# The end of a three-stage decoder layer: sums read by chain, and GpSimd's part of the last normalization moved to ScalarE and VectorE

## The chip, the cores and the metric

The kernel runs on one core of a Trainium2 chip. The metric is the device time of one execution in microseconds. Before the change three runs took 337.52, 337.79 and 339.3 us, so the median is 337.79 us. A profile of one execution is used for everything that is said of single instructions.

## What is computed

The input x holds 4 sequences of 256 tokens with 256 features. Three blocks follow each other, each as `x = layernorm(x + block(x))`:

- self-attention with rotary positions, in which a softmax part and a linear part (a memory of elu features) are mixed by a gate for each of the 16 heads;
- cross-attention to 64 context rows, with an RMS norm ahead and a gate behind;
- a mixture of experts: a router picks 8 of 64 experts for each token, each expert takes at most 64 tokens (capacity), computes `(silu(x wg) * (x wu)) wd` with an inner width of 96, and the results are added to their tokens with the router's weights.

```
w, sel = top_k(softmax(x @ gate_w.T), 8);  w = w / sum(w)
h      = silu(inp @ wg[e]) * (inp @ wu[e]);   out = h @ wd[e]
y[tok] += out[eid, slot] * w * valid
x      = layernorm(x + y)          # (x - mean) / sqrt(var + 1e-5)
```

The change concerns only the last two of these lines: adding up what the experts gave, and the last layer norm.

## The kernel before, in words

All of it is written by hand as one instruction stream for each engine, with a semaphore for each dependency. The first 220 us or so are the attention parts, batch by batch. Then come the experts, in 32 pairs (`PAIRS`): rows of a pair's tokens are gathered from DRAM (`xin_d`), turned, multiplied by the gate and up weights, gated, turned again and multiplied by the down weights. PE, DVE and ACT work on three pairs at once.

The results of a pair (128 rows of 256) leave in one of two ways. The first 29 pairs (`SCATTERED`) are added into DRAM by GpSimd, called POOL in the profile: an indirect DMA with an add (`scatter`, line 656). Successive scatters must not race, so there are three accumulators `acc_d[0..2]` (`CHAINS`), and pair p goes to chain p % 3, behind the scatter of p - 3. The chains thus close in the order 2 (pair 26), 0 (pair 27), 1 (pair 28). In an accumulator each token has two rows, one for each expert of the pair, so six rows of 256 have to be added for a token. Chain 0 also holds x itself. The last 3 pairs (`SUMMED`) are not scattered: ACT builds matrices of which token belongs to which row (`distance`, `membership`, lines 919 and 927), and PE multiplies them with the pair's results into PSUM (`summed`, line 2034), three f32 products for a tile of 128 tokens.

The end then works through 8 tiles (`TILES`) of 128 tokens:

- SP waits for all three chains (line 500) and issues 24 loads of 256 KB, tile by tile and in a tile chain by chain, into `fin` (line 503). `fin` lies over weights that are no longer needed.
- DVE adds three halves to three halves in one instruction of 768 elements (`halves_added`, line 1427), then two of the three results (`two_added`, line 1431).
- PE adds the two arrays that are left into the tile's PSUM bank by products with the identity (`sums_added`, line 2046). Five tiles of `summed` run ahead of the first `sums_added` (`AHEAD_OF_SUMS`), the others in between.
- DVE takes the statistics and the moments from PSUM (`row_stats`, `row_moments`, lines 1435 and 1439).
- POOL computes (var + 1e-5) ** -0.5 in two instructions of one element a partition (lines 671 and 673).
- DVE computes the shift, -mean times that (`row_shift`, line 1443), two rounds after the tile's halves.
- ACT writes total * scale + shift (line 948), and SP stores the tile (line 507).

```
for t in range(TILES):
    pool.wait_ge(S["fstat"], 2 * t + 2)
    nc.gpsimd.tensor_scalar(frstd[:, t:t + 1], fmv[:, t, 1:2], 1e-5, None, ALU.add)
    pool.wait_ge(S["frstd"], 2 * t + 1)
    nc.gpsimd.tensor_tensor(frstd[:, t:t + 1], frstd[:, t:t + 1], mhalf[:, 0:1], ALU.pow)
```

DVE's order of rounds is `halves_added(i)`, `two_added(i)`, `row_stats(i-1)`, `row_moments(i-1)`, `row_shift(i-2)`. In an expert round ACT's last copy out of PSUM is `outputs_moved` (line 912). PE's products go through one helper, line 1464, so its groups are told apart by their tiles: those with `gu_sb<-xp_t` operands at the end are `summed`, those with `early,con` are `sums_added`. An f32 product appears as two records. Line 82 is where the program's frame is opened, and the closing instructions of every engine carry it.

## Time and profile before

| | |
|---|---|
| median of three runs | 337.79 us (337.52 to 339.3) |
| span of the profiled execution | 337.0 us (336.96 with two digits) |
| span below the median of the runs | 0.83 us |
| busy: PE, DVE, POOL, ACT | 286.0, 232.2, 163.7, 146.2 us |
| mean granted clock of PE | 0.980 of full speed |
| last scatter starts | 301.93 us |
| loads of the sums issued from | 305.91 us |
| first halves added at | 311.57 us |
| last ACT work ends | 331.91 us |

The profile follows one execution. Each engine has a timeline of its instructions; a name with q (SPq, POOLq) is the engine's sequencer or queue, for what isn't arithmetic: issues, waits, closing. `out<-in` names tiles of the kernel; `early` is the buffer in which `fin` and the small arrays of the last norm lie. "Idle before" is what the engine waited, and the name behind the arrow is what released it. The clock is a share of PE's full 2.4 GHz. The span reaches from the first instruction to the last, the closing ones included. The profile names no time of its own for the execution besides its span.

### The profile page before, as it was taken

Reading aid. Unit: us, or ns where it says so; the run is one execution under the profiler, and the core shown is the slowest. Engines: PE = TensorE matmul, PEld = TensorE weight load, DVE = VectorE, ACT = ScalarE, POOL = GpSimd, SP = SyncE. Lnnn points to the kernel's source line nnn. Section 1 sums busy time; section 2 is a strip of 40 time slices with the busy share of each in tenths; the row PEclk is TensorE's granted clock in tenths of the full one; section 3 lists DMA queues with packets and bytes.
Section 4 is the critical chain, followed back from the end, with each engine's and each line's share of the span. In section 5 each row is a group of like instructions: output and inputs, shape, how many; then the busy total and the mean of one; then the engine's idle time right before and its main releaser. Section 6 shows DMA issues by size and latency. Waiting matters only on the chain.

```text
span 337.0 us, 5868 instructions
## 1 busy us (share of the span) xinstructions
PE 286.0 (85%) x1960; PEld 182.9 (54%) x1960; DVE 232.2 (69%) x538; ACT 146.2 (43%) x264; POOL 163.7 (49%) x176
## 2 busy tenths in 40 slices
PE   8687889899879998889979887779999999984860
PEld 4474545667558666476646554345555444453740
DVE  0749764598966999778891767768777687620792
ACT  3620584237944259652496326201343347730022
POOL 2003022500272655735647267877765588780382
PEclk9999999999999999999999999999999999999696
DMA  6779915499996231537813399578699977566971
GB/s 246 251 211 322 287 27 164 136 289 340 385 305 169 90 119 59 165 110 238 329 73 118 91 265 321 130 194 232 190 216 307 285 140 99 65 79 181 379 266 62
DMA packets 46975, 66.82 MB, mean 198 GB/s; under 512 B 5949, under 2 KB 32828, under 8 KB 46946
## 3 DMA queue, kind: packets, MB, share of 16 engines
q1 hardware_dynamic: 38976, 56.85, 54.1%
q0 software_dynamic: 7248, 9.07, 13.5%
q10 hardware_dynamic: 722, 0.53, 0.5%
q8 instruction: 16, 0.26, 0.3%
q14 instruction: 13, 0.11, 0.1%
HBM read 37.04 MB, written 28.36 MB: 194 GB/s over the span
## 4 chain that ended last, share of the span: by engine, by line
PE 36%; DVE 21%; issue 13%; DMA 11%; ACT 8%; POOL 6%; SPq 2%; POOLq 0%; ACTq 0%; DVEq 0%
PE O L1464 12%; PE M L1464 11%; DMA acc_d<-xp_t,idx_out 8%; DVE nmax L1033 7%; PE SB L1464 6%; PE SA L1464 3%; POOL xin_d L567 3%; DMA middle<-router 2%; ACT probs L703 2%; POOL acc_d L662 2%; DMA early<-acc_d 1%; PE O L1989 1%; ACT early L703 1%; DVE xp L1026 1%; DVE early L1429 1%
## 5 line engine op out<-in xcount | busy, mean ns | idle before, releaser
L567 POOL DMA_INDIRECT xin_d<-row,idx_slot x48 | 47.5, 989 | 26.5 <-issue 12.6
L662 POOL DMA_INDIRECT acc_d<-xp_t,idx_out x29 | 44.8, 1546 | 17.5 <-ACT xp_t L917 6.3
L1464 PE MATMUL M<-middle 128*128 128x256 f32 (+3 forms) x144 | 27.1, 369 | 5.1 <-DMA middle<-router 1.8
L1464 PEld LDWEIGHTS M<-middle 128*128 128x128 f32 (+1 forms) x144 | 19.4, 189 | 12.4 <-issue 6.3
L1464 PE MATMUL M<-ones_sq 128*128 128x512 bf16 x89 | 24.9, 404 | 1.4 <-POOL mhalf L517 1.4
L621 POOL TENSOR_TENSOR early<-early 128x1024 f32<-128x1024 f32 x3 | 6.4, 2145 | 38.2 <-ACT early L713 38.1
L1464 PE MATMUL SA<-early 96*128 96x256 bf16 (+1 forms) x128 | 19.4, 274 | 3.2 <-DVE nmax L1033 1.8
L1464 PE MATMUL SB<-early 96*128 96x256 bf16 (+1 forms) x128 | 19.3, 273 | 2.5 <-DVE middle L979 0.6
L1033 DVE TENSOR_REDUCE nmax<-SB 128x4 f32<-128x1024 f32 x16 | 19.5, 1217 | 2.5 <-PE SB L1464 2.5
L1033 DVE TENSOR_REDUCE nmax<-SA 128x4 f32<-128x1024 f32 x16 | 19.4, 1214 | 2.3 <-PE SA L1464 2.3
L1464 PE MATMUL O<-middle,early 128*128 128x256 f32 (+1 forms) x96 | 20.1, 355 | 0.8 <-DVE middle L1073 0.6
L904 ACT ACTIVATE xp<-M 128x96 f32<-128x96 f32 x32 | 7.9, 248 | 27.3 <-PE M L1464 27.3
L1464 PEld LDWEIGHTS O<-middle,early 128*128 128x128 f32 x96 | 16.1, 194 | 4.4 <-DVE middle L1073 1.6
L580 POOL DMA_INDIRECT xin_d<-att_f,idx_last x16 | 15.6, 977 | 5.4 <-issue 4.3
L1464 PEld LDWEIGHTS SA<-early 96*128 96x128 bf16 (+1 forms) x128 | 10.9, 97 | 12.9 <-DVE nmax L1033 5.5
L1429 DVE TENSOR_TENSOR early<-early 128x768 f32<-128x768 f32 x8 | 7.6, 950 | 14.6 <-DMA early<-acc_d 14.6
L1378 DVE COPY xp_t<-O 128x256 f32<-128x256 f32 x32 | 13.6, 424 | 4.1 <-PE O L1989 3.3
L1464 PEld LDWEIGHTS SB<-early 96*128 96x128 bf16 (+1 forms) x128 | 11.6, 97 | 8.6 <-issue 2.9
L1382 DVE SCALAR_TENSOR_TENSOR xp<-xp,M 128x96 f32<-128x96 f32 x32 | 8.1, 252 | 11.5 <-ACT xp L904 11.4
L793 ACT ACTIVATE early<-SB 32x1024 bf16<-32x1024 bf16 x8 | 7.7, 1004 | 15.0 <-PE SB L1564 15.0
L1464 PE MATMUL O<-early 128*32 128x256 f32 (+1 forms) x160 | 13.2, 365 | 1.1 <-ACT early L838 0.8
L671 POOL TENSOR_SCALAR early<-early 128x1 f32<-128x1 f32 x8 | 6.3, 787 | 15.1 <-DVE early L1441 15.1
(304 smaller groups left out, 685.7 us busy)
## 6 DMA issues: line engine op xcount, KB each, us to landing
acc_d<-zeros SPq DMA_DIRECT2D x3, 2176.0 KB, 17.6
early<-acc_d SPq DMA_DIRECT2D x24, 256.0 KB, 6.1
early<-early SPq DMA_DIRECT2D x46, 128.0 KB
xin_d<-zeros SPq DMA_DIRECT2D x1, 5136.0 KB, 19.3
early<-wgu SPq DMA_DIRECT2D x12, 384.0 KB, 8.1
middle<-wgu SPq DMA_DIRECT2D x12, 384.0 KB, 7.0
probs<-xin_d SPq DMA_DIRECT2D x20, 160.5 KB, 3.7
gu_sb<-wgu SPq DMA_DIRECT2D x8, 384.0 KB, 7.1
```

The costliest lines, as they stand in the source:

```text
L567: nc.gpsimd.indirect_dma_start(xin_d, bass.IndirectOffsetOnAxis(ap=idx[:, t, k:k + 1], axis=0), rows[:, t, 0:ROW], None, bounds_check=SLOT ...
L580: nc.gpsimd.indirect_dma_start(xin_d, bass.IndirectOffsetOnAxis(ap=idx_last[:, t, k:k + 1], axis=0), row_last[:, t, 0:ROW], None, bounds_c ...
L621: nc.gpsimd.tensor_tensor(rest[:], qk[:], parts[:, :, 0], ALU.subtract).then_inc(S["rest_r"], 1)
L662: nc.gpsimd.indirect_dma_start(acc_d[p % CHAINS], bass.IndirectOffsetOnAxis(ap=idx_out[:, p:p + 1], axis=0), yw[:, p % YRING, :], None, bo ...
L703: nc.scalar.activation(probs_of(g).rearrange("p a k t -> p (a k t)"), slot[g % 2][:], ACT.Exp, scale=HD ** -0.5).then_inc(S["s2_exp"], 1)
L793: nc.scalar.activation(q_op[SPLIT_ROWS:P, 4 * i:4 * i + 4], SB[0:32, 0:512].bitcast(BF16)[:, 0:T].unsqueeze(1).broadcast_to([32, 4, T]), A ...
L904: nc.scalar.activation(htanh[:, p % 2, :], M[:, p % 2, 0:INNER], ACT.Tanh, scale=0.5).then_inc(S["htanh"], 1)
L1033: nc.vector.tensor_reduce(nmax[:, 2 * g:2 * g + 2, :].rearrange("p h t -> p (h t)"), slot[g % 2][:].rearrange("p (n k) -> p n k", k=T), AX ...
L1378: nc.vector.tensor_copy(xin[:, p % 2].rearrange("p c s -> p (c s)"), O[:, p % 2, 0:D]).then_inc(S["xin"], 1)
L1382: nc.vector.scalar_tensor_tensor(hgate[:, p % 2, :], htanh[:, p % 2, :], 1.0, M[:, p % 2, 0:INNER], ALU.add, ALU.mult).then_inc(S["hgate"], 1)
L1429: nc.vector.tensor_tensor(fin[:, t, 0:3], fin[:, t, 0:3], fin[:, t, 3:6], ALU.add).then_inc(S["fpair"], 1)
L1464: return nc.tensor.matmul(o, l, r, start=start, stop=stop)
```

## The change

SP waits for the first chain to close alone (chain 2) and then reads its sums for four tiles at once, by two loads of 1 MB, into the places 4 and 5 of `fin`. After that it waits for the two other chains and reads them tile by tile, 16 loads of 256 KB, into places 0 to 3. DVE joins the halves of the first chain in two instructions of 1024 elements (`first_joined`), ahead of the rounds; `halves_added` takes 512 elements, `two_added` is gone. PE does `summed` for all eight tiles first and then adds three arrays for a tile instead of two. POOL has no work left behind the last scatter: ACT takes the root of the variance with `Sqrt` and a bias column of 1e-5 (`row_deviation`), DVE the reciprocal ahead of the shift. ACT asks for the root of tile i ahead of the normalization of tile i - 1. One `Sqrt` on the bias column runs ahead of the tiles. The places in the semaphores' list change with it.

```diff
...
@@ -56,7 +56,9 @@
...
-AHEAD_OF_SUMS = 5
+FIRST_CLOSED = SCATTERED % CHAINS
+LAST_CLOSED = tuple(c for c in range(CHAINS) if c != FIRST_CLOSED)
+FOUR = 4
...
@@ -155,6 +157,7 @@
         rstd = nrm[:, 0]
         shift = sb("shift", [P, 3, NT])
         mean_of = sb("mean_of", [P, P])
+        eps_col = sb("eps_col", [P, 1])
         maskr = sb("maskr", [1, B, MEM], U8)
         maskc = sb("maskc", [P, B], U8)
         maskf = sb("maskf", [P, B])
@@ -245,12 +248,17 @@
             return S["gu"][n % RING], 32 * (n // RING + 1)
 
 
+        def first_sums(q):
+
+            weights_in, count = loaded(MID_FROM + q * LATE_GRP)
+            return weights_in, count + 16
+
         ACCS = 2 * CHAINS
         fin = early[:, 0:TILES * ACCS * D].rearrange("p (t f d) -> p t f d", t=TILES, f=ACCS)
-        flat = early[:, TILES * ACCS * D:TILES * (ACCS * D + 10)]
+        flat = early[:, TILES * ACCS * D:TILES * (ACCS * D + 11)]
         fstats = flat[:, 0:6 * TILES].rearrange("p (t s) -> p t s", t=TILES)
         fmv = flat[:, 6 * TILES:8 * TILES].rearrange("p (t s) -> p t s", t=TILES)
-        frstd, fshift = flat[:, 8 * TILES:9 * TILES], flat[:, 9 * TILES:10 * TILES]
+        frstd, fshift, fstd = (flat[:, (8 + i) * TILES:(9 + i) * TILES] for i in range(3))
         fin_base = [32 * len(range(t, PAIRS - LATE - MID, RING)) if t < RING else 0 for t in range(TILES)]
 
 
...
@@ -496,11 +504,16 @@
 
             sp.wait_ge(S["wd_mm"], RING + LATE)
             sp.wait_ge(S["gu"][0], fin_base[0])
-            for c in range(CHAINS):
+            sp.wait_ge(S["scat"][FIRST_CLOSED], 16 * len(range(FIRST_CLOSED, SCATTERED, CHAINS)))
+            for q in range(TILES // FOUR):
+                sp.dma_start(fin[:, q * FOUR:(q + 1) * FOUR, 4:6, :].rearrange("p t h d -> p t (h d)"),
+                             acc_d[FIRST_CLOSED][q * FOUR * 2 * P:(q + 1) * FOUR * 2 * P].rearrange("(t p h) d -> p t (h d)", p=P, h=2)
+                             ).then_inc(first_sums(q)[0], 16)
+            for c in LAST_CLOSED:
                 sp.wait_ge(S["scat"][c], 16 * len(range(c, SCATTERED, CHAINS)))
             for t in range(TILES):
-                for c in range(CHAINS):
-                    sp.dma_start(fin[:, t, 2 * c:2 * c + 2, :],
+                for i, c in enumerate(LAST_CLOSED):
+                    sp.dma_start(fin[:, t, 2 * i:2 * i + 2, :],
                                  acc_d[c].rearrange("(r h) d -> r h d", h=2)[t * P:(t + 1) * P]).then_inc(S["gu"][t], 16)
             for t in range(TILES):
                 sp.wait_ge(S["fout"], t + 1)
@@ -521,6 +534,7 @@
             nc.gpsimd.memset(ones_row[:], 1.0).then_inc(S["setup"], 1)
             nc.gpsimd.memset(sel_sum[:], 0.0).then_inc(S["setup"], 1)
             nc.gpsimd.memset(mean_of[:], 1.0 / D).then_inc(S["setup"], 1)
+            nc.gpsimd.memset(eps_col[:], 1e-5).then_inc(S["setup"], 1)
             pool.wait_ge(S["zeroed"], 1)
             pool.wait_ge(S["consts"], 16)
             nc.gpsimd.tensor_copy(zeros[:, D + E:ROW], con[:, CONST["dump"]]).then_inc(S["zeroed"], 1)
@@ -666,12 +680,6 @@
             for p in range(SCATTERED):
                 scatter(p)
 
-            for t in range(TILES):
-                pool.wait_ge(S["fstat"], 2 * t + 2)
-                nc.gpsimd.tensor_scalar(frstd[:, t:t + 1], fmv[:, t, 1:2], 1e-5, None, ALU.add).then_inc(S["frstd"], 1)
-                pool.wait_ge(S["frstd"], 2 * t + 1)
-                nc.gpsimd.tensor_tensor(frstd[:, t:t + 1], frstd[:, t:t + 1], mhalf[:, 0:1], ALU.pow).then_inc(S["frstd"], 1)
-
 
         @block.scalar
         def _(act):
@@ -942,11 +950,24 @@
                     else:
                         distance(j)
 
-            for t in range(TILES):
+            act.wait_ge(S["setup"], 8)
+            nc.scalar.activation(gate_tmp[:, 0:1], eps_col[:], ACT.Sqrt).then_inc(S["gates"], 1)
+
+            def row_deviation(t):
+                act.wait_ge(S["fstat"], 2 * t + 2)
+                nc.scalar.activation(fstd[:, t:t + 1], fmv[:, t, 1:2], ACT.Sqrt, bias=eps_col[:]).then_inc(S["fstd"], 1)
+
+            def row_normalized(t):
+                act.wait_ge(S["frstd"], t + 1)
                 act.wait_ge(S["fshift"], t + 1)
-                act.wait_ge(S["frstd"], 2 * t + 2)
                 nc.scalar.activation(fin[:, t, 0], total_of(t), ACT.Identity, scale=frstd[:, t:t + 1], bias=fshift[:, t:t + 1]
                                      ).then_inc(S["fout"], 1)
+
+            for i in range(TILES + 1):
+                if i < TILES:
+                    row_deviation(i)
+                if i >= 1:
+                    row_normalized(i - 1)
 
 
         @block.vector
@@ -1424,13 +1445,14 @@
                 if i >= 1:
                     inner_values(i - 1)
 
+            def first_joined(q):
+                dve.wait_ge(*first_sums(q))
+                tiles = slice(q * FOUR, (q + 1) * FOUR)
+                nc.vector.tensor_tensor(fin[:, tiles, 4], fin[:, tiles, 4], fin[:, tiles, 5], ALU.add).then_inc(S["fpair"], 1)
+
             def halves_added(t):
-                dve.wait_ge(S["gu"][t], fin_base[t] + 16 * CHAINS)
-                nc.vector.tensor_tensor(fin[:, t, 0:3], fin[:, t, 0:3], fin[:, t, 3:6], ALU.add).then_inc(S["fpair"], 1)
-
-            def two_added(t):
-                dve.wait_ge(S["fpair"], t + 1)
-                nc.vector.tensor_tensor(fin[:, t, 0], fin[:, t, 0], fin[:, t, 1], ALU.add).then_inc(S["fadd"], 1)
+                dve.wait_ge(S["gu"][t], fin_base[t] + 16 * len(LAST_CLOSED))
+                nc.vector.tensor_tensor(fin[:, t, 0:2], fin[:, t, 0:2], fin[:, t, 2:4], ALU.add).then_inc(S["fpair"], 1)
 
             def row_stats(t):
                 dve.wait_ge(S["total"], t + 1)
@@ -1441,15 +1463,18 @@
                 nc.vector.bn_aggr(fmv[:, t], fstats[:, t]).then_inc(S["fstat"], 1)
 
             def row_shift(t):
+                dve.wait_ge(S["fstd"], t + 1)
+                nc.vector.reciprocal(frstd[:, t:t + 1], fstd[:, t:t + 1]).then_inc(S["frstd"], 1)
                 dve.wait_ge(S["fstat"], 2 * t + 2)
-                dve.wait_ge(S["frstd"], 2 * t + 2)
+                dve.wait_ge(S["frstd"], t + 1)
                 nc.vector.tensor_scalar(fshift[:, t:t + 1], fmv[:, t, 0:1], frstd[:, t:t + 1], -1.0, ALU.mult, ALU.mult
                                         ).then_inc(S["fshift"], 1)
 
+            for q in range(TILES // FOUR):
+                first_joined(q)
             for i in range(TILES + 2):
                 if i < TILES:
                     halves_added(i)
-                    two_added(i)
                 if 1 <= i <= TILES:
                     row_stats(i - 1)
                     row_moments(i - 1)
@@ -2038,23 +2063,24 @@
                     pe.wait_ge(S["hid"], 2 * PAIRS)
                 if t == 4:
                     pe.wait_ge(S["hid_ev"], PAIRS)
+                    pe.wait_ge(S["yw"], PAIRS)
                 for j in range(SUMMED):
                     pe.wait_ge(S["belongs"], 2 * j + 2)
                     pe.wait_ge(S["yw"], SCATTERED + j + 1)
                     mm(total_of(t), belongs[:, j, t * P:(t + 1) * P], yw[:, (SCATTERED + j) % YRING, :], j == 0, False)
 
             def sums_added(t):
-                pe.wait_ge(S["fpair"], t + 1)
-                mm(total_of(t), ident, fin[:, t, 2], False, False)
-                pe.wait_ge(S["fadd"], t + 1)
-                mm(total_of(t), ident, fin[:, t, 0], False, True).then_inc(S["total"], 1)
-
-            for t in range(AHEAD_OF_SUMS):
+                pe.wait_ge(S["fpair"], t // FOUR + 1)
+                mm(total_of(t), ident, fin[:, t, 4], False, False)
+                pe.wait_ge(S["fpair"], TILES // FOUR + t + 1)
+                for h in range(2):
+                    m = mm(total_of(t), ident, fin[:, t, h], False, h == 1)
+                m.then_inc(S["total"], 1)
+
+            for t in range(TILES):
                 summed(t)
             for t in range(TILES):
                 sums_added(t)
-                if t + AHEAD_OF_SUMS < TILES:
-                    summed(t + AHEAD_OF_SUMS)
 
 
 def place_of(h):
```

## Rows read from the trace of the kernel before

**Rows 1.** The chain that ended last, 300 to 338 us: start us, us, what
```profile
306.76 4.79 DMA early<-acc_d
...
318.01 1.29 PE SB L1464 x6
...
331.35 0.56 ACT early L948
```

**Rows 2.** Closing instructions (line 82): count, duration ns min/median/max, first and last start us
```profile
L82 POOLq EVENT_SEMAPHORE  x2: 17/17/17, 336.8 to 336.9; - x2
...
L82 POOLq DRAIN  x1: 6338/6338/6338, 330.4 to 330.4; - x1
...
L82 SPq DRAIN  x1: 7/7/7, 333.8 to 333.8; - x1
```

**Rows 3.** Timeline, DVE, 311 to 330 us: start us, us, what
```profile
311.57 0.96 DVE L1429 TENSOR_TENSOR early<-early 128x768 f32<-128x768 f32 x1 [14.09 <-DMA early<-acc_d]
...
325.12 0.95 DVE L1429 TENSOR_TENSOR early<-early 128x768 f32<-128x768 f32 x1
326.10 0.42 DVE L1433 TENSOR_TENSOR early<-early 128x256 f32<-128x256 f32 x1
326.44 0.42 DVE L1437 BATCH_NORM_STATS2 early<-SA 128x6 f32<-128x256 f32 x1
326.90 0.18 DVE L1441 BATCH_NORM_AGGREGATE early<-early 128x2 f32<-128x6 f32 x1
327.06 0.21 DVE L1446 TENSOR_SCALAR early<-early 128x1 f32<-128x1 f32 x1
327.19 0.95 DVE L1429 TENSOR_TENSOR early<-early 128x768 f32<-128x768 f32 x1
```

**Rows 4.** Timeline, PE, 300 to 331 us
```profile
305.18 1.46 PE L1464 MATMUL SA<-xp_t,gu_sb 128*128 128x256 f32 x6
312.59 2.08 PE L1464 MATMUL O<-early,con 128*128 128x256 f32 x4 [5.95 <-DVE early L1429]
314.46 2.69 PE L1464 MATMUL SA<-xp_t,gu_sb 128*128 128x256 f32 x6
```

**Rows 5.** Windows: us, busy of PE, PEld, DVE, ACT, POOL, PE clock, DMA share, GB/s
```profile
307.00:313.00 6.00, 0.41 (x1) 0.41 (x2) 1.38 (x2) 0.00 (x0) 0.00 (x0) 0.76 0.92 292
313.00:325.00 12.00, 11.14 (x42) 8.85 (x41) 9.85 (x24) 1.69 (x3) 6.64 (x8) 0.84 1.05 390
310.00:310.50 0.50, 0.00 (x0) 0.00 (x0) 0.00 (x0) 0.00 (x0) 0.00 (x0) 0.61 0.80 258
316.50:317.00 0.50, 0.50 (x3) 0.35 (x3) 0.41 (x1) 0.00 (x0) 0.42 (x2) 0.56 1.06 410
```

**Rows 6.** Timeline, SP's queue, 300 to 338 us
```profile
305.91 12.24 SPq L503 DMA_DIRECT2D early<-acc_d  x24
```

**Rows 7.** Timeline, POOL, 299 to 338 us, the first and last of three scatters
```profile
298.21 1.56 POOL L662 DMA_INDIRECT acc_d<-xp_t,idx_out  x1 [0.30 <-issue]
...
301.93 1.54 POOL L662 DMA_INDIRECT acc_d<-xp_t,idx_out  x1 [0.30 <-issue]
```

**Rows 8.** DVE's reciprocal, line 1319: duration ns min/median/max
```profile
L1319 DVE RECIPROCAL tsum<-tsum x2: 155/156/156, 216.8 to 219.8; 128x1 f32<-128x1 f32 x2
```

**Rows 9.** POOL's first instruction for a tile, line 671
```profile
L671 POOL TENSOR_SCALAR early<-early x8: 221/970/1046, 315.7 to 330.1; 128x1 f32<-128x1 f32 x8
```

**Rows 10.** DMA issues in 296 to 298 us: KB each, median us to landing
```profile
acc_d<-xp_t,idx_out POOLq DMA_INDIRECT x2, 3.8
```

**Rows 11.** DMA in 257 to 259 us: packets with rate, and issues
```profile
DMA packets 352, 0.51 MB, mean 254 GB/s; under 512 B 40, under 2 KB 259, under 8 KB 351
...
acc_d<-xp_t,idx_out POOLq DMA_INDIRECT x2, 8.1
```

**Rows 12.** Groups of ACT, line 685
```profile
L685 ACT ACT_TABLE_LOAD  x1: 1283/1283/1283, 2.8 to 2.8; - x1
L685 ACT ACTIVATE gate_tmp<-par x1: 216/216/216, 5.7 to 5.7; 128x16 f32<-128x16 f32 x1
```

More of the change, by code:

```diff
@@ L317, in build @@
                   "hot", "sent_mm", "whole", "idx_out", "gt_mm", "xin", "gu_mm", "htanh",
-                  "hgate", "hid", "hid_mm", "hid_ev", "wd_mm", "yw", "fadd", "fpair", "fstat", "fshift",
-                  "frstd", "belongs", "total", "fout", "stored", "passed"):
+                  "hgate", "hid", "hid_mm", "hid_ev", "wd_mm", "yw", "fpair", "fstat", "fshift",
+                  "fstd", "frstd", "belongs", "total", "fout", "stored", "passed"):
             S[n] = ctx.enter_context(nc.semaphore(n))
```

## Prediction

> **What bounds the kernel now.** Only the end is touched, so I read the end. The chain that ended last [rows 1] has a load of the sums (4.79 us), then PE and DVE by turns, and its last ACT piece ends at 331.91. The span ends at 336.96. The rows of the closing instructions [rows 2] fill the 5.05 us between: SPq is through at 333.8, when the last store has landed, but POOLq has a DRAIN of 6338 ns that began at 330.4, behind POOL's last work, and so ends at 336.73; only then come the closing semaphores, at 336.8 to 336.9. POOL's drain sets the end, not the last store.
>
> Then the pace. DVE's timeline [rows 3] shows a round of 2.07 us (325.12 to 327.19) without a gap. From start to start: halves 0.98, two_added 0.34, stats 0.46, moments 0.16, shift 0.13. The first halves start at 311.57, the last at 327.19, 15.62 us for seven rounds: 14.49 of full rounds and 1.13 of early waits. Those are PE's: it stood 5.95 us until 312.59 [rows 4], its clock fell to half (1.2 GHz) in 310.0 to 310.5 and was back at 2.4 GHz from about 316.95 [rows 5], and six records took 2.69 us where the same six had taken 1.46 [rows 4].
>
> Last the transfers. SP issues 24 loads from 305.91, 0.51 us each [rows 6]. DMA moves 292 GB/s in 307 to 313 and 390 in 313 to 325 [rows 5]. A tile's three loads (0.79 MB) at 390 GB/s are 2.02 us, just DVE's round: two bounds lie on top of each other.
>
> **The change, part by part.**
>
> *POOL leaves the end.* Its last work becomes the scatter that ends at 303.47 [rows 7]. A drain of 6.34 us from there is over by 309.8, hidden by the sums. What is late next is the last store: SPq's drain at 333.8 is 1.89 us after the last ACT work, and 0.23 us lie between the end of POOL's drain and the span's. The 5.05 us behind ACT become 2.12: **-2.93 us**.
>
> *DVE's round.* Halves go from 768 to 512 elements. Rows 3 have 0.95 us for 768 and 0.42 for 256, so 1.035 ns an element and 0.69 us for 512; 0.61 from start to start, as an instruction that doesn't need its predecessor starts 0.08 before that ends (two_added and stats). two_added goes. The reciprocal takes 156 ns on 128x1 [rows 8], 0.19 with a follower that needs it. The round is 0.61 + 0.46 + 0.16 + 0.19 + 0.13 = 1.55 us. Seven are 10.85 instead of 15.62, the early waits gone too (PE, below): **-4.77 us**.
>
> With POOL gone, might DVE's own instructions get shorter? The halves took 0.96 us at 311.57, with POOL idle, and 0.95 later beside POOL's work [rows 3]; it was POOL's first instruction that went from 0.22 to 0.97 us, about one halves long [rows 9]. So nothing is taken. The Trainium skill (SBUF — State Buffer, "SBUF: two separate sides") states that a VectorE instruction with two SBUF inputs and a GpSimd one that reads SBUF exclude each other on a shared port for their whole length, whichever starts first. By that DVE could be held too, by POOL's first instruction for 0.22 us [rows 9] in seven rounds, and the sum would be 1.5 us lower; in this trace the one that was held is POOL.
>
> *PE.* A tile now takes three f32 products, six records: 1.29 us when queued at full clock [rows 1], less than 1.55, so PE doesn't pace. At half clock six take 2.69 [rows 4], and it would; so the gap counts. `summed` of tiles 5 to 7, moved ahead, adds 3 x 1.29 = 3.87 us to the stretch that ended at 306.64, and the first join's product 0.5: PE works to 311.0. The wait added at t == 4 is for a copy that tile 0's third product has already waited for: nothing. Before, the clock fell 3.5 us after PE stopped. The new gap, 311.0 to 313.9 (tile 0 below, and 0.69), is 2.9 us. I take the clock as kept.
>
> *Loads of the first closed chain.* Scatter 26 starts at 298.21 [rows 7]; landing takes 3.8 us in this quiet stretch [rows 10], so at 302.1. SP issues two loads of 1 MB from 302.2, 0.4 to 0.6 us each by the others, with nothing else to do. DMA's first bytes came 1.1 us after the issue before, so 303.3. The joins, 1024 elements by the rate above, cost 1.22 us each on DVE. The second megabyte lands by 311.9 and its join ends by 313.1, under the wait for tile 0. Without that cover each would cost its 1.22.
>
> *The first tile.* Tile 0 of the two last chains is whole when 2.62 MB have moved, and a lag: before, 1.33 MB had moved (307 to 311.57 at 292 GB/s) when its 0.79 were complete, 0.54 more, at 390 GB/s 1.4 us. At 292 GB/s less 0.13 MB of a scatter, 1.5 MB are there by 308.9, 2.62 at 390 by 311.8, tile 0 at 313.2. But the last scatters now share the engines with the big loads. No row has a scatter that loads catch halfway; bounds are 3.8 us to landing (quiet) and 8.1 (beside loads, DMA at 254 GB/s) [rows 10, 11]. The last chain closes between 305.8 and 310.0. I take 308.4, nearer to the loaded row, as the loads start 1.4 us into that scatter. From there to tile 0 it was 5.66 us with three loads, with two some 4.8: 313.2 too. I take **313.2**; ends 312.3 and 315.0. Against 311.57: **+1.63 us**. Later tiles follow at 1.34 us (0.52 MB at 390), faster than DVE; reading ends near 321, before 325.
>
> *The tail.* From the last halves to the last ACT work it is 327.19 to 331.91, 4.72 us. After: halves 0.69, a semaphore 0.04, two products 1.03, semaphore 0.04, stats 0.46, moments 0.18, to ACT 0.09, root. No row has Sqrt; ACT takes 216 ns for 128x16 without a bias tile [rows 12] and 0.56 for 256 wide with bias and scale tiles [rows 1]: between, near the smaller, 0.20. Then tile 7's reciprocal ends at 3.06 and its shift at 3.30; ACT has tile 6's normalization in between (2.86 to 3.42), so tile 7's runs from 3.44 to 4.00: **-0.72 us**. In the rounds before, each root is asked for a round ahead of its reciprocal, so no stall.
>
> *Root table and the rest.* One table load of 1.28 us [rows 12], between ACT's last copy at 300.6 and the first root at 316: hidden; open it would cost its 1.28. One small memset on POOL at the start, and a semaphore: nothing, beside POOL's idle time there.
>
> **Sum.** -2.93 - 4.77 + 1.63 - 0.72 = -6.8 us: the span goes from 336.96 to 330.2. The median of the three runs, 337.79, is 0.83 above the profiled span; with the same distance, **331.0**.
>
> **Rivals.**
>
> *Cold PE behind a late chain.* The last scatter takes its full 8.1 us, tile 0 lands at 315.0, PE stands 4.7 us and starts at half clock. For 4.36 us (312.59 to 316.95 before) a tile takes about 2.5, so 1.74 are done instead of 2.8; DVE loses 1.66, and 1.8 come from the later start: span 333.6, **334.5**. For: 3.5 us sufficed in rows 5, and 2.9 is not far. Against: only a part of the scatter overlaps. 0.18.
>
> *The drain stays.* Perhaps POOL's drain waits for something at the end, such as the stores; then the -2.93 falls away: **333.9**. For: nothing in the trace explains a drain of 6.3 us where SPq's takes 7 ns. Against: it starts on POOL's last instruction and outlasts the last store by 3 us. 0.12.
>
> *Table loads in every tile (slower).* ACT now alternates between Sqrt and Identity. If the one's table lacks the other, a tile costs two loads: 0.20 + 0.56 + 2.57 = 3.33 us. From 316, when the first moments are there, eight tiles are 26.6: ACT ends at 342.6, the span at 344.7, **345.5**. It decides from 2.36 us a tile on (334.86 less 316, over eight), so one load would not do it. Against: one load in the whole trace serves Exp, Tanh, Copy, Identity, Abs and Relu. The Trainium skill (ScalarE: Activation LUTs, "Table sets: the hidden batching unit") says that cheap functions, identity among them, are in every set; by that this rival is void. 0.05.
>
> *The change doesn't bring what it says*: both of the first two rivals, or the halves waiting for DMA in every tile at the early 292 GB/s as well: 337.4, within 0.5%. 0.07.
>
> The forecast itself 0.58.
>
> **How the numbers follow.** 0.5% is 1.7 us, about what a measurement of this kernel can tell from no change: faster is below 336.1, slower above 339.5. The forecast and the first two rivals are faster: 0.88. Same 0.06, slower 0.06 (the tables, and the far edge of the last rival). Low end: tile 0 at 312.3 and rounds of 1.50 give a span of 328.9, so 329.7. High end: the dearer of the first two rivals and 0.9 us of the bounds on top, 335.4; beyond both ends lies some 0.15.
>
> **What would show it.** Right: POOLq's drain starts near 303.5, and the span ends 2.1 us after ACT; DVE's rounds are 1.5 to 1.6 us; tile 0's halves start between 312.3 and 315; PE's six records take 1.3 to 1.5 us throughout; ACT has two table loads. Wrong: halves that wait for DMA beyond tile 1 (reading is the bound), rounds near 2.5 us at half clock, a POOL drain at the end, a last scatter landing after 310, or table loads between the roots.

## The result, and the profile after

The changed kernel takes 334.19 us (median of 20 runs, 332.14 to 336.56), the kernel before 337.54 (20 runs beside it). The ratio is 0.9907, with an interval of 0.9883 to 0.9932: by the ratio 3.1 us faster, between the medians 3.35, where 6.8 were forecast. The time lies within the range that was given, but less than half of the gain came.

The profiled execution took 334.56 us with a span of 332.3. I compare sections of it with those of before, counted from the start of the last scatter (301.93 before, 301.37 after), since what comes ahead of it was not changed.

| section | before | forecast | after |
|---|---|---|---|
| last scatter's start to its landing | 3.98 | 6.5 | 8.81 |
| last scatter's start to tile 0's halves | 9.64 | 11.27 | 12.25 |
| first to last halves (seven rounds) | 15.62 | 10.85 | 12.46 |
| last halves to the last ACT work's end | 4.72 | 4.00 | 4.06 |
| from there to the end of the span | 5.05 | 2.12 | 2.16 |
| last scatter's start to the end | 35.03 | 28.2 | 30.93 |

Landings are taken at the load that SP issues on them. First the end: the closing instructions after, as in [rows 2] before.

```profile
L84 POOLq EVENT_SEMAPHORE  x2: 17/17/17, 332.1 to 332.2; - x2
L84 POOLq DRAIN  x1: 13712/13712/13712, 300.3 to 300.3; - x1
...
L84 SPq DRAIN  x1: 7/7/7, 332.1 to 332.1; - x1
```

POOLq's drain now starts at 300.3, while the last scatter is still to come, takes 13.7 us and is over at 314.0, when the sums are only beginning. SPq's drain, behind the last store, ends the span. That is the part of the forecast that came as written.

Then SP's queue and DVE's timeline after, to be held against [rows 6] and [rows 3].

```profile
301.48 0.94 SPq L509 DMA_DIRECT2D early<-acc_d  x2
310.18 8.20 SPq L516 DMA_DIRECT2D early<-acc_d  x16
```

```profile
308.41 1.23 DVE L1451 TENSOR_TENSOR early<-early 128x1024 f32<-128x1024 f32 x1 [11.45 <-DMA early<-acc_d]
311.79 1.23 DVE L1451 TENSOR_TENSOR early<-early 128x1024 f32<-128x1024 f32 x1 [2.16 <-DMA early<-acc_d]
313.62 0.69 DVE L1455 TENSOR_TENSOR early<-early 128x512 f32<-128x512 f32 x1 [0.60 <-DMA early<-acc_d]
315.78 0.69 DVE L1455 TENSOR_TENSOR early<-early 128x512 f32<-128x512 f32 x1 [1.47 <-DMA early<-acc_d]
...
317.24 0.69 DVE L1455 TENSOR_TENSOR early<-early 128x512 f32<-128x512 f32 x1
319.04 0.43 DVE L1459 BATCH_NORM_STATS2 early<-O 128x6 f32<-128x256 f32 x1 [1.11 <-PE O L1489]
...
319.97 0.68 DVE L1455 TENSOR_TENSOR early<-early 128x512 f32<-128x512 f32 x1
...
324.56 0.68 DVE L1455 TENSOR_TENSOR early<-early 128x512 f32<-128x512 f32 x1
325.16 0.42 DVE L1459 BATCH_NORM_STATS2 early<-SA 128x6 f32<-128x256 f32 x1
325.62 0.18 DVE L1463 BATCH_NORM_AGGREGATE early<-early 128x2 f32<-128x6 f32 x1
325.72 0.13 DVE L1467 RECIPROCAL early<-early 128x1 f32<-128x1 f32 x1
325.95 0.21 DVE L1470 TENSOR_SCALAR early<-early 128x1 f32<-128x1 f32 x1
326.08 0.68 DVE L1455 TENSOR_TENSOR early<-early 128x512 f32<-128x512 f32 x1
```

The big loads go out at 301.48, 0.1 us after the last scatter starts (0.3 was worked out). But the tile loads follow only at 310.18. A round in the steady part is 1.52 us (324.56 to 326.08; 1.55 forecast). The early ones are not: 313.62, 315.78, 317.24, 319.97. Two kinds of wait are in them. DVE waited 1.47 us for tile 1's loads. And in the round that ends at 319.97 and took 2.73 us it waited 1.11 us for PE. The next rows show PE after, as in [rows 4], and the windows, as in [rows 5].

```profile
307.23 2.75 PE L1489 MATMUL SB<-xp_t,gu_sb 128*128 128x256 f32 x12
309.82 0.59 PE L1489 MATMUL O<-early,con 128*128 128x256 f32 x2
314.37 4.63 PE L1489 MATMUL O<-early,con 128*128 128x256 f32 x10 [3.96 <-DVE early L1455]
318.80 3.04 PE L1489 MATMUL M<-early,con 128*128 128x256 f32 x12
```

```profile
310.00:312.00 2.00, 0.41 (x2) 0.01 (x1) 0.21 (x1) 0.00 (x0) 0.00 (x0) 1.00 0.56 151
312.00:314.00 2.00, 0.00 (x0) 0.00 (x0) 1.40 (x2) 0.00 (x0) 0.00 (x0) 0.64 0.97 343
312.50:313.00 0.50, 0.00 (x0) 0.00 (x0) 0.50 (x1) 0.00 (x0) 0.00 (x0) 0.54 1.00 385
314.00:316.00 2.00, 1.63 (x4) 1.37 (x5) 0.54 (x2) 0.00 (x0) 0.00 (x0) 0.50 0.99 343
316.00:318.50 2.50, 2.50 (x8) 1.97 (x7) 1.78 (x4) 0.29 (x1) 0.00 (x0) 0.50 1.02 319
319.00:326.00 7.00, 7.00 (x30) 5.17 (x29) 6.25 (x24) 3.60 (x9) 0.00 (x0) 0.97 0.80 298
319.25:319.50 0.25, 0.25 (x2) 0.24 (x1) 0.22 (x1) 0.00 (x0) 0.00 (x0) 0.77 1.06 369
```

PE finished `summed` and the first join's product at 310.41 and then stood for 3.96 us. Its clock fell to half (1.2 GHz) just after 312.5 (0.54 is the mean of 312.5 to 313), before the first halves were there, and came back to 2.4 GHz only at about 319.4 (0.77 in 319.25 to 319.5). In between, ten records took 4.63 us. This is what the rival "cold PE behind a late chain" describes. That its time, 334.5 us, is also nearly the measured one is partly luck: its span was 333.6, and 332.3 was measured; that surplus of 1.3 us and a distance from span to time that was 1.4 us too short nearly cancel.

### The profile page after: what moved, and what is told of

Same layout as the page of the kernel before. It is cut to its first block, busy times and chain, and to the rows that moved or that the text cites. A ratio compares the mean times of both kernels' runs of the same rounds, so it can differ in the third digit from the quotient of the medians.

```text
span 332.3 us, 5892 instructions
## 1 busy us (share of the span) xinstructions
PE 289.4 (87%) x1976; PEld 185.9 (56%) x1976; DVE 230.1 (69%) x540; ACT 149.9 (45%) x274; POOL 152.1 (46%) x161
## 3 DMA queue, kind: packets, MB, share of 16 engines
q0 software_dynamic: 7248, 9.07, 13.7%
## 4 chain that ended last, share of the span: by engine, by line
PE 45%; DVE 20%; DMA 10%; issue 10%; ACT 8%; POOL 4%; SPq 2%; POOLq 0%; DVEq 0%; ACTq 0%
PE M L1489 14%; PE O L1489 13%; DVE nmax L1054 7%; DMA acc_d<-xp_t,idx_out 7%; PE SB L1489 7%; PE SA L1489 5%; POOL xin_d L581 3%; PE O L2014 2%; DMA middle<-router 2%; ACT probs L711 2%; ACT early L711 1%; DVE xp L1047 1%; DVE xmax L1045 1%; SPq L404 1%; DMA early<-acc_d 1%
## 5 line engine op out<-in xcount | busy, mean ns | idle before, releaser
L1489 PEld LDWEIGHTS M<-ones_sq 128*128 128x128 bf16 x89 | 8.7, 102 | 8.9 <-issue 2.1
L1412 DVE SCALAR_TENSOR_TENSOR xp<-xp,probs,M 64x96 f32<-64x96 f32 x40 | 12.5, 313 | 1.4
```

The lines of the kernel that those rows point to most:

```text
L1412: nc.vector.scalar_tensor_tensor(hid[h, p % 2, :], hgate[h, p % 2, :], gath(p)[h, c:c + 1], M[h, p % 2, INNER:2 * INNER], ALU.mult, ALU.mu ...
L1489: return nc.tensor.matmul(o, l, r, start=start, stop=stop)
```

## Experiments

All ratios are to the kernel before on the same chip, with their 95% intervals, from 5 to 12 executions of the variant each, except where one execution is said. Two variants are compared by their ratios, as not all ran on the same chip.

**1. The kernel before once more** (no edit; one execution).

> The kernel before, profiled a second time, to see how far one profile of it stands from another. The first profile's span of 337.0 us sits on an execution of about 339.3 us if the distance between time and span is the 2.26 us of the changed kernel; so a second one should have a span of 333 to 336 us. The sections of the end should repeat: POOLq's closing drain of some 6.3 us from POOL's last work (5.0 us between the last ACT work and the end), rounds of 2.07 us, and 3.8 us from the last scatter to the first load. If the drain is 3 us or more shorter here, then part of the 4.7 us between the two profiles was chance.

Measured: 337.17 us with a span of 335.3, from the last scatter's start to the end 34.8 us (35.03 in the first profile), first to last halves 16.02, from ACT's end to the span's end 5.0, POOLq's drain 6342 ns. So the whole end repeats within 0.3 us, but its sections less well: tile 0's halves start 9.05 us after the last scatter's start here (9.64 in the first profile), and the seven rounds take 0.4 us more. The span is 1.7 us shorter, nearly all of it ahead of the end: the last scatter starts at 300.48 instead of 301.93. The distance from span to time is 1.87 us here, and 1.76 to 1.89 in 69 other executions of the kernel before; it is 2.26 in the profiled run of the changed kernel. The prediction's 0.83 was the distance of a span from the median of other, quicker executions.

**2. POOL's work at the end again, and nothing that waits for it.**

```diff
             for p in range(SCATTERED):
                 scatter(p)
+            pool.wait_ge(S["fstat"], 2 * TILES)
+            nc.gpsimd.memset(mhalf[:], -0.5).then_inc(S["setup"], 1)
```

> The changed kernel with one memset on POOL behind the last tile's moments and nothing that waits for it: only POOL's last work is late again. Drain theory (the closing drain follows POOL's own last work): the memset ends at about 328.8, the drain some 5.7 us later, so the span ends near 334.5 to 335.5 instead of 332.3, 4.4 us or more behind ACT's last work, and the time rises by 2.0 to 3.2 us (0.6 to 0.95%). Rival (the drain waited for the stores or for the end of the others): the span ends 2.1 us behind the last ACT work, and the time is unchanged within 0.5 us.

Measured: 0.9986 (0.9958 to 1.0014) against the changed kernel's 0.9907, so 0.8%, 2.7 us. The memset of 8 columns on POOL and the closing instructions of this kernel:

```profile
L684 POOL MEMSET mhalf<- x1: 106/106/106, 330.4 to 330.4; 128x8 f32 x1
```

```profile
L84 POOLq DRAIN  x1: 5855/5855/5855, 330.4 to 330.4; - x1
...
L84 SPq DRAIN  x1: 7/7/7, 333.8 to 333.8; - x1
```

The memset ends at 330.5, the drain at 336.2, the span at 336.8, 5.0 us behind ACT's last work (331.83). Nothing needed that memset. The memset came 1.6 us later than expected, as the whole end was later in this profile, where the last scatter took 10.1 us to its landing. The drain ends 5.7 us after POOL's own last work, here, in both profiles of before and in experiment 4; the rival by which it waits for the stores falls. The time outside the span is 1.83 us here, as in the kernel before, and 2.26 without the memset.

**3. The root alone moved** (loads, sums and order of before; ACT and DVE as after; POOL idle; the root's semaphore is another, already there).

```diff
-            for t in range(TILES):
-                pool.wait_ge(S["fstat"], 2 * t + 2)
...
+                nc.scalar.activation(fstd[:, t:t + 1], fmv[:, t, 1:2], ACT.Sqrt, bias=eps_col[:]).then_inc(S["htanh"], 1)
...
+                nc.vector.reciprocal(frstd[:, t:t + 1], fstd[:, t:t + 1]).then_inc(S["frstd"], 1)
```

> The kernel before with the other half of the change alone: root on ACT, reciprocal on DVE, POOL idle behind its last scatter; loads and sums as before. Drain theory: the end comes 2.1 to 2.2 us after the last ACT work instead of 5.05 (-2.9), 0.4 us more lie outside the span, DVE's round goes from 2.07 to about 2.25 us with the reciprocal (+1.3 over seven), and the tail gives back 0.2: -1.0 to -1.8 us, a ratio of 0.995 to 0.997. Rival (POOL's instructions had held up DVE's or the loads): rounds stay at 2.07 or below and the ratio is under 0.993.

Measured: 0.9957 (0.9929 to 0.9985). DVE's rounds are 2.25 us and the end comes 2.2 us after the last ACT work, both as expected. The rival falls: the halves still take 0.95 to 0.96 us with POOL idle beside them, so POOL's instructions had not held them up.

**4. The sums alone changed** (the root on POOL as before).

```diff
+            for t in range(TILES):
+                pool.wait_ge(S["fstat"], 2 * t + 2)
+                nc.gpsimd.tensor_scalar(frstd[:, t:t + 1], fmv[:, t, 1:2], 1e-5, None, ALU.add)
...
```

> The changed kernel with POOL's two instructions a tile for the root again: the first half of the change alone. If the two halves add up: the drain is back (5.0 us or more behind the last ACT work), rounds are about 1.35 to 1.6 us, tile 0 is as late as in the changed kernel (12 to 13.5 us after the last scatter's start) and PE as cold, and the time is 1.5 to 2.5 us above the changed kernel's, a ratio of 0.995 to 0.998 to the kernel before. Rival (the shorter rounds carry the gain by themselves): a ratio below 0.993.

Measured: 0.9966 (0.9938 to 0.9993). The drain is back, 6340 ns, and the later rounds are 1.34 to 1.67 us. Tile 0's halves start 12.0 us after the last scatter, and PE's clock falls here too. The two halves multiplied give 0.992; the change as a whole has 0.9907. Within the intervals they add up, and neither brings 0.5% surely by itself.

**5. PE kept busy.** Eight more f32 products add zeros to tile 7's total, ahead of `sums_added`.

```diff
             for t in range(TILES):
                 summed(t)
+            for _ in range(8):
+                mm(total_of(7), zeros[:, 0:P], zeros[:, 0:D], False, False)
             for t in range(TILES):
                 sums_added(t)
```

> The changed kernel, with eight more f32 products of zeros behind the eight tiles of summed (they add 0 to tile 7's total), so that PE is busy until about 313.3 instead of 310.4 us and its clock should not fall. Cold-PE theory: the clock stays at 2.4 GHz, DVE's early waits vanish, the seven rounds from the first to the last halves take 10.7 to 11.2 us instead of 12.46, and the time falls by 1.3 to 1.7 us against the changed kernel (0.4 to 0.5%; against the kernel before a ratio of about 0.986). DMA theory: the first rounds are late because the loads of tiles 1 and 2 arrive late (DVE waited 1.47 us for the second one); then the seven rounds still take 11.8 us or more and the time falls by less than 0.7 us.

Measured: 0.9877 (0.9848 to 0.9906). The windows of this kernel, with the same columns:

```profile
310.00:313.00 3.00, 3.00 (x16) 2.64 (x15) 0.42 (x1) 0.00 (x0) 0.00 (x0) 1.00 0.69 217
313.00:316.00 3.00, 2.41 (x12) 1.80 (x11) 1.50 (x2) 0.00 (x0) 0.00 (x0) 1.00 0.98 320
316.00:318.50 2.50, 1.76 (x9) 1.13 (x7) 1.97 (x5) 0.29 (x1) 0.00 (x0) 1.00 1.04 372
```

```profile
314.17 0.69 DVE L1455 TENSOR_TENSOR early<-early 128x512 f32<-128x512 f32 x1 [0.36 <-DMA early<-acc_d]
316.46 0.69 DVE L1455 TENSOR_TENSOR early<-early 128x512 f32<-128x512 f32 x1 [1.60 <-DMA early<-acc_d]
...
317.78 0.69 DVE L1455 TENSOR_TENSOR early<-early 128x512 f32<-128x512 f32 x1
...
319.32 0.68 DVE L1455 TENSOR_TENSOR early<-early 128x512 f32<-128x512 f32 x1
...
325.41 0.68 DVE L1455 TENSOR_TENSOR early<-early 128x512 f32<-128x512 f32 x1
```

The clock is 1.00 from 310 us until PE's last product, and seven rounds take 11.24 us instead of 12.46, although tile 0 was no earlier (12.36 us after the last scatter's start). So 1.2 of the 1.6 us by which the rounds missed the forecast are the clock. The rest is the wait for tile 1's loads, 1.60 us here: not all early waits vanished, so neither expectation holds in full, and both causes are there. By the ratios the gain on the changed kernel is 0.3%, about 1.0 us; the two intervals overlap, so its size is known from the sections rather than from the ratios.

**6. The big loads behind all three waits.**

```diff
-            sp.wait_ge(S["scat"][FIRST_CLOSED], 16 * len(range(FIRST_CLOSED, SCATTERED, CHAINS)))
+            for c in range(CHAINS):
+                sp.wait_ge(S["scat"][c], 16 * len(range(c, SCATTERED, CHAINS)))
             for q in range(TILES // FOUR):
...
-            for c in LAST_CLOSED:
-                sp.wait_ge(S["scat"][c], 16 * len(range(c, SCATTERED, CHAINS)))
```

> The changed kernel with the two big loads behind all three waits instead of one: same instructions, no early reading. Contention theory (the big loads stretch the last scatter from 3.8 to 8.7 us): the last scatter lands 3.8 us after its start again, all loads start near 305.3, the first halves start 12.5 to 14.5 us after the last scatter's start (12.25 in the changed kernel), so early reading brought 0 to 2 us only, and the time rises by 0.5 to 2 us. Rival (early reading is worth its full 4 us, and the last scatter is late for another reason): the last scatter still takes over 7 us, or the time rises by 3.5 to 5 us.

Measured: 0.9959 (0.9934 to 0.9984). The last scatter starts at 300.26 and the loads are issued from 304.30, 4.0 us later; tile 0's halves start 13.5 us after the scatter. So without reads ahead of it the scatter is quick again, and early reading as the change has it is worth 1.3 us in the section and 0.5% (1.8 us) by the ratios, of the 4 us by which it starts earlier.

Where the rest goes is seen in the DMA queues (columns: packets, MB, share of 16 engines). q0 carries the scatters, q1 the loads. First before, 304 to 305.5 us, then after, 303 to 306.5 and 306.5 to 310.

```profile
q0 software_dynamic: 144, 0.13, 80.8%
```

```profile
q1 hardware_dynamic: 465, 0.94, 91.8%
```

```profile
q1 hardware_dynamic: 491, 0.98, 80.5%
q0 software_dynamic: 144, 0.13, 24.0%
```

Before, the last scatter's 144 packets ran from 304.0, 2.1 us after its start, to 305.4. After, not one packet of q0 moved in 303 to 306.5, while the loads had the engines for themselves. All 144 came between 306.7 and 309.8, from 5.4 us after the scatter's start on, beside the packets of the loads. So two things happened to it. It began 3.3 us late, when 1.0 of the 2.1 MB had moved, which is the size of the first big load; and beside the second load it took 3.1 us instead of 1.4. The forecast had only the second of these, a scatter stretched by the loads beside it.

The Trainium skill (DMA: Bandwidth & Descriptors, "Queues, rings and completion order") says that an engine takes turns between the queues it has work for, a packet at a time, and that such a packet is a bundle, as a rule of 9 to 17 descriptors and at most 64. With short turns both queues should have moved in 303 to 306.5, if the scatter's descriptors were there; this trace has none of q0. Either they came to the engines late, or the turns were as long as a big load. Which of the two it was is open.

**7. Only the first megabyte ahead.** The second big load goes out behind tile 3's loads, its join runs ahead of tile 4's halves.

```diff
...
+            first_chain(0)
             for c in LAST_CLOSED:
                 sp.wait_ge(S["scat"][c], 16 * len(range(c, SCATTERED, CHAINS)))
             for t in range(TILES):
+                if t == FOUR:
+                    first_chain(1)
...
```

> The changed kernel with only the first big load (tiles 0 to 3) ahead of the last two scatters; the second one is issued behind the loads of tile 3, and its join runs ahead of tile 4's halves. Contention theory: with 1 MB instead of 2 MB in front, the last scatter lands after 6 to 7.5 us instead of 8.7, tile 0's halves start 9.5 to 11 us after the last scatter's start instead of 12.25, PE's gap is under 3 us and its clock stays, and the time falls by 1 to 2.5 us against the changed kernel (a ratio of 0.984 to 0.988). Rival (reading as a whole is the bound): tile 0 is early but the halves of tiles 4 to 7 wait for DMA, the last halves start no more than 0.7 us earlier after the last scatter, and the gain is under 0.7 us.

Measured: 0.995 (0.9919 to 0.998), 0.4% above the changed kernel (the intervals overlap) where 0.3 to 0.7% below was expected. The contention theory fell in this form; the rival, by which the reading as a whole is the bound, comes nearer. The windows tell why. Behind the first megabyte there is little left to move until the scatter lands:

```profile
308.00:310.00 2.00, 2.00 (x11) 1.64 (x10) 1.23 (x1) 0.00 (x0) 0.00 (x0) 1.00 0.09 14
324.00:326.00 2.00, 2.00 (x7) 1.56 (x6) 1.86 (x7) 1.22 (x3) 0.00 (x0) 0.50 1.05 379
```

The last scatter still took 7.8 us to land, as its packets again began late, 4.7 us after its start, when 0.85 of the 1.05 MB had moved. So the engines were nearly idle (share 0.09) in 308 to 310: the second megabyte that could have moved there was held back. Tile 0's halves start 11.2 us after the scatter, but DVE waits 0.75 us for the second big load at tile 4, and reading ends later. PE's clock fell twice: ahead of tile 0, where PE stood 2.92 us, and again in 324 to 326, though PE had stood only 1.77 us ahead of its products for tile 4 and was at work again. The last halves start 26.3 us after the scatter instead of 24.7. PE's two waits in this kernel:

```profile
313.60 4.11 PE L1492 MATMUL O<-early,con 128*128 128x256 f32 x10 [2.92 <-DVE early L1458]
...
322.32 4.72 PE L1492 MATMUL SA<-early,con 128*128 128x256 f32 x12 [1.77 <-DVE early L1454]
```

With the zero products on top:

> The kernel half_first with the eight f32 products of zeros of warm_pe. If half_first's clock stays up by itself, these 3.4 us of work on PE only stand in tile 0's way: the same time or up to 1 us more. If its clock fell in the longer wait for tile 4, they don't help there either. If it fell ahead of tile 0, the time is 1 us below half_first's.

Measured: 0.9961 (0.9924 to 0.9998). They don't help: the clock stays up ahead of tile 0, but it is at 0.50 in 322 to 324 here too, where products ahead of tile 0 don't reach.

**8. The big loads behind scatter 27's landing.**

```diff
-            sp.wait_ge(S["scat"][FIRST_CLOSED], 16 * len(range(FIRST_CLOSED, SCATTERED, CHAINS)))
+            for c in (FIRST_CLOSED, 0):
+                sp.wait_ge(S["scat"][c], 16 * len(range(c, SCATTERED, CHAINS)))
```

> The changed kernel with one wait more ahead of the big loads: for scatter 27 too, so that their first bytes come near 3.4 us after the last scatter's start instead of 1.3. Queue theory (reads that are in the engines' queues ahead of the scatter's descriptors are served first; in the changed kernel the last scatter's packets began 5.1 us after its start instead of 2.1): the last scatter's packets now go ahead of the reads, it lands after 3.8 to 5 us instead of 8.7, and the tile loads follow the big ones without a gap. The first halves start 12 to 12.8 us after the last scatter's start (12.25 in the changed kernel), since 2.6 MB must still come first; the time is within 0.7 us of the changed kernel's, a ratio of 0.989 to 0.993. Rival (any read beside a scatter stretches it): landing still takes over 7 us, and the time rises by 1 us or more.

Measured: 0.9921 (0.989 to 0.9952). The last scatter of this kernel on POOL, SP's queue, and the first tile's halves:

```profile
300.01 1.54 POOL L677 DMA_INDIRECT acc_d<-xp_t,idx_out  x1 [0.30 <-issue]
```

```profile
301.89 0.98 SPq L510 DMA_DIRECT2D early<-acc_d  x2
304.40 8.07 SPq L517 DMA_DIRECT2D early<-acc_d  x16
```

The scatter lands after 4.4 us, and the tile loads go out right behind the big ones. Tile 0's halves start at 312.32, 12.3 us after the scatter: the same as in the changed kernel. Two prices cancel, as expected: reads that start 2 us later, and a last chain that closes 4.4 us sooner. The expectation's picture of the queue was too simple, though: in the changed kernel the scatter's packets waited for one of the two queued loads and ran beside the other (experiment 6).

> second_closed with the eight f32 products of zeros on PE. By the cold-PE theory it gains 1.0 to 1.5 us on second_closed (0.3 to 0.45%), as warm_pe did on the changed kernel: a ratio of 0.985 to 0.989, seven rounds in 10.7 to 11.3 us.

Measured: 0.9857 (0.9836 to 0.9879), 332.36 us in the median, with seven rounds in 10.35 us (313.32 to 323.67) and a mean granted clock of 0.999. The rounds are 0.35 us faster than the low end of what was expected. It is the best of the kernels tried, 0.5% below the changed one and 1.4% below the kernel before. The rounds and the scatter's landing (4.2 us) are now as quick as forecast or quicker; tile 0 is not, at 12.3 us after the scatter's start.

**9. A quarter of a megabyte ahead** (one execution; tile 0's sums are read twice; the edit is against experiment 6's kernel).

```diff
...
+            sp.dma_start(fin[:, 0, 4:6, :], acc_d[FIRST_CLOSED].rearrange("(r h) d -> r h d", h=2)[0:P]).then_inc(weights_in, 16)
+            sp.wait_ge(weights_in, count + 16)
             for c in range(CHAINS):
                 sp.wait_ge(S["scat"][c], 16 * len(range(c, SCATTERED, CHAINS)))
```

> The kernel first_late with a quarter of a megabyte of the first chain read ahead of the last scatters' landing (tile 0's sums, which the big load reads once more later). Only the last scatter's time to landing counts. Queue theory: it waits for 256 KB at most, under 1 us, and lands after 3.8 to 4.8 us. Rival (a fixed price for any read issued ahead of the scatter's descriptors, as 1 MB and 2 MB delayed it about the same): it lands after 6.5 us or more.

Measured: 5.4 us from the last scatter's start (299.30) to the next load (304.66), and its first packets at 301.7, 2.4 us from its start. So a small read holds its start back by only 0.3 us, but the landing is 0.6 us later than the queue theory allowed; neither expectation holds in full. The fixed price is out.

**10. Experiments 7 and 8 together.**

> half_first with the same wait for scatter 27. Queue theory: the last scatter lands after 3.8 to 5 us, tile 0's halves start 9.5 to 11 us after the last scatter's start, PE's gap is about 2 us and its clock is kept ahead of tile 0; there is no stretch of idle DMA between the first megabyte and the tile loads (2 us in half_first). Reading ends 2 us sooner than in half_first, and the ratio is 0.982 to 0.989. Rival (the order of reading makes up for nothing, since DVE waits at tile 4 for the second megabyte and PE cools there): ratio 0.990 or more.

Measured: 0.9873 (0.9846 to 0.99). Its profile belongs to an execution of 337.11 us, far above the median of 332.44, so only sections of it can be read: the last scatter lands after 5.1 us (just above what was expected), PE's clock is kept ahead of tile 0, where it stands 1.4 us, tile 0's halves start 9.85 us after its start, DVE then waits 2.14 us for tile 1 and 0.91 for the second big load. By the ratios it is 0.8% faster than experiment 7 at the same order of loads, and the two intervals don't overlap; this again is the last scatter's price. It is no better than experiment 8 with its zero products.

## Why the prediction missed

*POOL leaves the end* (-2.93): held. 5.05 became 2.16, and putting work back at POOL's end cost 2.7 us by the ratios (experiment 2). Not foreseen was that time outside the span grows by 0.4 us with it (1.87 to 2.26). The length that was taken for the drain, 6.34 us from 303.47, was no property of it: it was over at 314.0 instead of 309.8, which did no harm.

*DVE's round* (1.55 us): held in the steady part, 1.52. The sum over seven rounds, 10.85, did not: it needed tile 1 in time and a warm PE. Measured are 12.46, with one round of 2.73 us at half clock, which was among the forecast's signs of being wrong ("rounds near 2.5 us"); experiments 5 and 8 give 11.24 where PE is warm and 10.35 where tile 1 comes nearly in time too. DVE's halves take 0.69 and 0.68 us, the reciprocal 0.13, so its own instructions were sized right, and no instruction of DVE got shorter by POOL's absence (experiment 3).

*PE* ("I take the clock as kept"): this step failed. The gap was forecast as 2.9 us, from 311.0 to 313.9, and was 3.96, from 310.41 to 314.37. Counted from the last scatter's start, PE stopped as forecast (9.0 us, 9.1 forecast) and tile 0 was late (the step below). But the clock fell 2.1 us after PE stopped, not 3.5, so by this trace the forecast's own gap of 2.9 would have been enough; in experiment 7 PE stood just 2.92 us, and the clock was at half behind it. The one fall seen before was no bound. The Trainium skill (TensorE: Matmul & The Clock Gate, "Part 1: The HAM clock gate") says that the number of slow matmuls after a start differs from run to run of one kernel. Something like it shows here between kernels: the clock came back 4.4 us after PE's first product in the kernel before, and 5.0 us after it in the changed one.

*The first tile* (closing at 308.4, so 6.5 us of landing): failed too. It was 8.8 us, above even the upper bound of 8.1 from scatters beside weight loads. The picture was half of it: the scatter was slowed by the reads beside it, by 1.7 us, but 3.3 us more came from its packets, which did not start until the first big load was through (experiments 6 to 8). What saved most of it is that the 2 MB moved meanwhile; tile 0 was only 0.98 us late, 12.25 against 11.27. Tile 1 paid too: its loads were issued so late that the engines stood nearly empty from 310.5 to 311.5 (66 and 70 GB/s). "A last scatter landing after 310" was among the forecast's signs of being wrong, and it came (310.2).

*The tail* (-0.72): -0.66. Sqrt takes 295 ns with its bias tile, not 200; the estimate was too low, since the 128x16 row had no bias tile; the one Sqrt here without a bias tile took 203 ns.

*Root table*: one load of 1283 ns at 300.12, hidden, and none between the tiles. The slower rival is void, as the row of one load for six functions and the rule of the Trainium skill (ScalarE: Activation LUTs, "Table sets: the hidden batching unit") had it, by which cheap functions like identity are in every set: eight roots and eight Identity instructions ran on this one load.

```profile
L958 ACT ACTIVATE early<-early,eps_col 128x1 f32<-128x1 f32 x8 | 2.4, 295 | 20.8 <-DVE early L1463 20.8
L954 ACT ACT_TABLE_LOAD x1 | 1.3, 1283 | 0.0
```

*From span to median* ("with the same distance"): this step failed as well. The 0.83 us was the distance between the span of one execution and the median of others, not the time around a span. The true distance is 1.87 before and 2.26 after. By it the profiled execution of before took some 338.8 us, an estimate, as its own time isn't on record: 1.3 us above the median of 20. So part of the gain from 336.96 was counted from an execution slower than the median: the spans differ by 4.7 us, the medians by 3.35.

So the miss of 3.2 us (334.19 against 331.0) splits like this: rounds +1.61, tile 0 +0.98, tail and end +0.10, a start of the last scatter 0.56 us earlier -0.56, the distance +1.43, and this execution above its median -0.37; together 3.19. The misses partly cancel, so that the time fell within the range is no merit of the sum. Of the rounds' part 1.2 is the clock by experiment 5. "Cold PE behind a late chain" had 0.18; it deserved more, because both of its conditions hang together: whatever makes the last scatter late also lengthens PE's gap.

## What to carry to other kernels

Look at the closing instructions of each engine before believing that the last store ends a kernel: an engine with a long drain should finish its work early, even if another one has to do a little more. A read that becomes possible early is not free if something that others wait for is about to enter the same engines; here waiting 2 us with it cost nothing that could be measured and made the last add land twice as fast. When PE has to wait ahead of the part that paces the end, don't count on one gap seen in one trace as the limit for its clock; products of zeros in the gap gave back 1.2 us here, but only where they stood right ahead of the work (experiments 5 and 7). And compare a span with a span: the median of other executions belongs to another run.

## What was not expected of the hardware

- POOL's drain has no length of its own. It ended 5.7 us after POOL's last arithmetic in four profiles (both of before, experiments 2 and 4). With scatters last it ended 3.7 to 3.8 us after SP issued the loads that wait for the last landing, in all ten such profiles: at 314.0 against 310.2 after the change, at 308.0 against 304.3 with the loads late.
- A scatter's packets (queue q0) began 2.1 us after its start with no load issued at the same moment, 2.4 us with 256 KB, 4.7 us with 1 MB and 5.4 us with 2 MB (experiments 6 to 9).
- The clock fell 2.1 us after PE's last product in the changed kernel, 3.5 us after it in the kernel before, and 4.2 us after it in experiment 2, each time after a long stretch at full work.
